# Graph attention on one core: two value blocks of a group put together, the fourth output product in another PSUM bank, the residuals moved behind the third step's logits

## The chip, the cores and the metric

One NeuronCore of a Trainium2 chip runs the whole problem. The metric is the device time of one execution in microseconds: 617.13 us is the median of three runs of the kernel before (617.01 to 617.89). Lower is better.

## The reference

64 graphs of 128 nodes with 384 features, 12 heads of 32 features, everything in float32:

```python
q = (x @ Wq.T).reshape(B, N, 12, 32); k = (x @ Wk.T)...; v = (x @ Wv.T + bv)...
a = einsum('bnhd,bmhd->bhnm', q, k) * 384**-0.5 + adj[:, None]
a = where(all(a == 0, axis=-1)[..., None], -inf, a)
a = nan_to_num(softmax(a, axis=-1))
o = einsum('bhnm,bmhd->bnhd', a, v).reshape(B, N, 384) @ Wo.T + bo
x = layernorm(x + o)
```

## The kernel before

Four graphs are one group, so there are 16 groups. The 384 features are three chunks of 128, that is, of four heads. A unit is one chunk of one graph (its four heads, 128x512 numbers), so a group has three chunks of four units. Each engine has its own program, in an order written out by hand, and semaphores join them. `bodies` gives each engine a first group, a body for g = 1, a loop over g = 2 to 14, a body for g = 15, and one for the end. The bodies are the same code with flags (`prev2`, `prev`, `cur`, `nxt`) that tell whether groups g-2, g-1, g and g+1 exist.

One pass of the body has three steps s = 0, 1, 2. TensorE (`body` of `pe`) does in every step: the value products of one chunk of an older stage (`values`, line 834), the scores of chunk s of group g (`scores`, line 813), a first half of projections, the transposes of the probabilities of the chunk of the step before (`transposes`, line 822), and a second half of projections. The projections are those of q and k (line 777), of v (line 787) and the output product (`project_out`, line 797). Every projection is split into three float32r products, of which each is one matmul for each chunk of 128. They use the full 128x128 array. `scores` contracts over 32 partitions, four heads beside each other in rows of the array. `values` has 32 output rows for each head, four heads beside each other in columns of the array. Each block of `scores` or of `values` has 32 matmuls.

The value products of chunk 1 of group g-1 stand in step 0, those of chunk 2 in step 1, and those of chunk 0 of group g itself in step 2. All three go into one PSUM bank, `ps_oT`. ScalarE reads the bank (`round_oT`, line 366) into the high part `oT_hi`, then VectorE subtracts (`low_oT`, line 514) for the low part `oT_lo`, and only then may the next value block overwrite the bank.

PSUM has eight banks: four `ps_scores` (they hold the scores, and later the transposed probabilities), `ps_oT`, and three `ps_proj`. The projections go round the three. The output products of the four graphs use `ps_proj` 2, 0, 1 and 2 again (`OUT_BANK`). The fourth therefore waits until VectorE has read the first (`residual` of graph 0, line 544), which stands before the logits of step 2 for that reason.

VectorE does, in each step, the low part of the value products, then sixteen operations that make logits and their row extremes from the scores (`minus_logits`, line 473), then the row sums' inverses and masks, copies and residuals, and the layer norm. In each step, TensorE's transposes wait for the last logits (`logits_done`), because they overwrite the banks that hold the scores. ScalarE makes the exponentials (line 343), the copies of q and k (line 353) and of the transposed probabilities (`copy_probs_T`, line 359). GpSimd scales the probabilities (line 270), and SyncE issues the loads and stores.

Of the kernel before, what the change touches and what calls it, by code (L numbers as in the profile page):

```python
# [14 lines left out]
GB = 4  # L15


def graph_attention(nc, x, xT, adj, wqT, wkT, wvT, woT, bv, bo, out):
# [10 lines left out]
    A_RING, E_RING, PT_RING = 4, 12, 4  # L29
# [4 lines left out]
    with ctx:  # L34
# [119 lines left out]
        def oT_slot(g, c):  # L154

            return NC + c if c < 2 and known(g, GROUPS - 1) else c

# [169 lines left out]
        def _(act):  # L327
# [27 lines left out]
            def copy_probs_T(g, u):  # L355
                act.wait_ge(transposed, at(g, UNITS, u))
                if u % GB == 0 and not (known(g, 0) and u == 0):
                    act.wait_ge(values_done, at(g, STEPS, u // GB - 1))
                nc.scalar.copy(probs_T[:, u % PT_RING].rearrange("p h n -> p (h n)"), ps_scores[u % GB][:]) \  # L359
                    .then_inc(probs_T_done, 1)  # L360

            def round_oT(g, c, first):
                act.wait_ge(values_done, at(g, STEPS, c))
                if c == 0 and not first and not known(g, GROUPS - 1):
                    act.wait_ge(out_product, at(g - 1, GB, GB - 1))
                nc.scalar.copy(oT_hi[:, oT_slot(g, c)], ps_oT[:]).then_inc(oT_hi_done, 1)  # L366
# [44 lines left out]
            def body(g, prev2, prev, cur, nxt):  # L411
                for s in range(STEPS):
                    w = chunk_of(g, s - 2, prev, cur)
                    if w and s < 2 and (prev2 or s):
                        round_oT(*w, first=False)
# [7 lines left out]
                    if w and s == 2:  # L423
                        round_oT(*w, first=False)
# [18 lines left out]
        def _(dve):  # L443
# [68 lines left out]
            def low_oT(g, c):  # L512
                dve.wait_ge(oT_hi_done, at(g, STEPS, c))
                nc.vector.tensor_tensor(oT_lo[:, oT_slot(g, c)], ps_oT[:], oT_hi[:, oT_slot(g, c)].bitcast(F32), ALU.subtract) \  # L514
                    .then_inc(oT_lo_done, 1)
# [16 lines left out]
            def first_probs_T(u):  # L532
                dve.wait_ge(transposed, at(0, UNITS, u))
                if u >= GB:
                    dve.wait_ge(values_done, at(0, STEPS, u // GB - 1))
                nc.vector.tensor_copy(probs_T[:, u % PT_RING].rearrange("p h n -> p (h n)"), ps_scores[u % GB][:]) \  # L536
                    .then_inc(probs_T_done, 1)
# [140 lines left out]
            def body(g, prev2, prev, cur, nxt):  # L678
# [3 lines left out]
                for s in range(STEPS):  # L682
# [3 lines left out]
                    w = chunk_of(g, s - 2, prev, cur)  # L686
                    if w and s < 2 and (prev2 or s):
# [13 lines left out]
                    if w and s == 0 and not prev2:  # L701
                        low_oT(*w)
# [11 lines left out]
                    if prev and cur and s == 2:  # L714
                        residual(g - 1, 3, ps_proj[OUT_BANK[3]])
# [3 lines left out]
                    if w and s == 2:  # L719
                        low_oT(*w)  # L720
# [21 lines left out]
                    if cur and (s == 0 or s == 2):  # L742
                        inverse_of_sums(g, GB * s + 3)
                    if cur and nxt and s == 1:
                        scale_of_rows(g, GB * s + 3)
# [3 lines left out]
        def _(pe):  # L749
# [52 lines left out]
            def scores(g, c, prev):  # L802
                pe.wait_ge(qk_copied, at(g, 2 * NC, 2 * c + 1))
                if known(g, GROUPS - 1) and c == 2:

                    pe.wait_ge(probs_T_done, at(g, UNITS, GB - 1))
# [18 lines left out]
            def values(g, c, very_first):  # L825
# [3 lines left out]
                if not very_first:  # L829
                    pe.wait_ge(oT_lo_done, at(g, STEPS, c - 1))  # L830
                for b in range(GB):
                    for h in range(HC):
                        ch = (c * HC + h) * HD
                        last = pe.matmul(ps_oT[h * HD:(h + 1) * HD, b * N:(b + 1) * N], v[:, b, ch:ch + HD],  # L834
                                         probs_T[:, b, h], start=True, stop=True)
                last.then_inc(values_done, 1)

            def first_half(g, s, outs=(1, 2, 3)):
# [10 lines left out]
                if s == 2:  # L849
                    for b in outs:  # L850
                        pe.wait_ge(*((v_done, at(g, GB, b + 1)) if b < 3 else (y_done, at(g - 1, GB, 0))))
# [3 lines left out]
                        project_out(g - 1, b, ps_proj[OUT_BANK[b]])  # L855

            def second_half(g, s, nxt):
                if s == 0:
                    pe.wait_ge(qk_copied, at(g, 2 * NC, 2))
                    project_qk(g, 4)  # L860
                    pe.wait_ge(qk_copied, at(g, 2 * NC, 3))
                    project_qk(g, 5)
                if s == 1:
                    pe.wait_ge(v_done, at(g, GB, 0))
                    project_v(g, 3)
                    if nxt:
# [3 lines left out]
                        project_out(g - 1, 0, ps_proj[OUT_BANK[0]])  # L870
# [65 lines left out]
            def body(g, prev2, prev, cur, nxt):  # L936
# [9 lines left out]
                for s in range(STEPS):  # L946
                    if not nxt and s == 2:
                        scores(g, 2, prev)
                        values(g, 0, very_first=False)
                        first_half(g, 2, outs=(0, 1))  # L950
                        pe.wait_ge(logits_done, at(g, UNITS, UNITS - 1))
                        transposes(g, 1)
                        first_half(g, 2, outs=(2,))
                        values(g, 1, very_first=False)
                        first_half(g, 2, outs=(3,))
# [4 lines left out]
                    first_half(g, s)  # L960
# [3 lines left out]
                    second_half(g, s, nxt)  # L964
# [32 lines left out]
```

## Time and profile before

| | |
|---|---|
| median of three runs | 617.13 us |
| the profiled execution | 617.69 us |
| its span | 615.6 us |
| TensorE matmul busy | 604.9 us (98%) |
| VectorE busy | 556.2 us (90%) |
| ScalarE busy | 474.3 us (77%) |
| GpSimd busy | 373.1 us (61%) |
| mean granted TensorE clock | 0.998 of full speed |

The span is the time from the first to the last recorded instruction. The execution's own time is 2.1 us more than its span. Busy times overlap, so their sum means nothing. Matmuls are pipelined, and one row's length is longer than its spacing to the next: the start of a block of matmuls and the start of the block behind it give what the block costs.

### The profile page before, as it was taken

How to read it: one execution, taken by the hardware profiler on the slowest of the kernel's cores; microseconds unless marked ns; L12 is line 12 of the kernel's file. 1: busy time of each engine (PE TensorE's matmuls, PEld its weight loads, DVE VectorE, ACT ScalarE, POOL GpSimd, SP SyncE). 2: the span in 40 equal slices, each digit the busy share in tenths (PEclk: the TensorE clock that was granted, in tenths of full speed). 3: DMA queues.
4: the chain of work that ended last, by engine and by line, in shares of the span. 5: the costliest groups of instructions: out<-in, count | busy, mean ns of one | idle time of the engine just before them, and what ended most of it. 6: DMA issues, size and time to landing. Idle time of an engine off the chain costs nothing.

```text
span 615.6 us, 19088 instructions
## 1 busy us (share of the span) xinstructions
PE 604.9 (98%) x5882; PEld 533.1 (87%) x5882; DVE 556.2 (90%) x2559; ACT 474.3 (77%) x1878; POOL 373.1 (61%) x393
## 2 busy tenths in 40 slices
PE   8989999999999999999999999999999999999995
PEld 7868989898898988989889898988989889898895
DVE  5887998999899999999999989998999999999997
ACT  3988786887778878787787868877688777877891
POOL 3675664746657476583756747466574665837752
PEclk9999999999999999999999999999999999999999
DMA  8220031311303131031310313113031310313102
GB/s 273 95 70 2 13 118 45 119 51 58 113 0 119 51 112 58 0 119 51 119 51 5 118 46 119 51 52 118 0 119 51 109 62 0 119 51 104 53 2 103
DMA packets 30695, 44.99 MB, mean 73 GB/s; under 512 B 1232, under 2 KB 28368, under 8 KB 30672
## 3 DMA queue, kind: packets, MB, share of 16 engines
q1 hardware_dynamic: 30672, 44.70, 21.1%
q8 instruction: 12, 0.20, 0.1%
q14 instruction: 11, 0.09, 0.0%
HBM read 32.11 MB, written 12.58 MB: 73 GB/s over the span
## 4 chain that ended last, share of the span: by engine, by line
PE 92%; DVE 4%; ACT 2%; DMA 1%; issue 1%; SPq 0%; POOLq 0%; POOL 0%; DVEq 0%
PE ps_proj L777 30%; PE ps_proj L797 17%; PE ps_proj L787 16%; PE ps_scores L822 13%; PE ps_scores L813 8%; PE ps_oT L834 8%; DVE neg_logits L473 2%; ACT probs L343 1%; DMA wk_raw<-in_wkT 1%; DVE abs_max L481 0%; DVE row_scale L494 0%; DVE v L523 0%; SPq L189 0%; DVE probs_T L536 0%; ACT q_sb L353 0%
## 5 line engine op out<-in xcount | busy, mean ns | idle before, releaser
L343 ACT ACTIVATE probs<-neg_logits,neg_max 128x128 f32<-128x128 f32 x768 | 300.2, 404 | 96.2 <-DVE neg_max L473 96.2
L270 POOL TENSOR_TENSOR probs<-probs,row_scale 128x512 f32<-128x512 f32 x192 | 203.7, 1065 | 217.8 <-DVE row_scale L494 217.5
L473 DVE CUSTOM_DVE_ANT_0 neg_logits<-ps_scores,neg_adj 128x128 f32<-128x128 f32 x768 | 165.8, 285 | 1.5 <-PE ps_scores L813 1.2
L343 ACT ACTIVATION_READ_ACCUMULATOR probs<-neg_logits,neg_max 128x1 f32 x768 | 154.0, 201 | 0.0
L481 DVE TENSOR_REDUCE abs_max<-neg_logits 128x4 f32<-128x512 f32 x192 | 126.1, 676 | 0.0
L359 ACT COPY probs_T<-ps_scores 128x512 f32<-128x512 f32 x189 | 96.9, 602 | 16.4 <-PE ps_scores L822 16.3
L822 PE MATMUL ps_scores<-ident,probs 128*128 128x128 f32 x768 | 91.8, 273 | 1.8 <-DVE neg_max L473 1.8
L822 PEld LDWEIGHTS ps_scores<-ident,probs 128*128 128x128 f32 x768 | 86.4, 141 | 5.9 <-DVE neg_max L473 2.7
L797 PE MATMUL ps_proj<-wo_hi,oT_hi 128*128 128x384 f32 x189 | 65.9, 349 | 0.0
L797 PE MATMUL ps_proj<-wo_hi,oT_lo 128*128 128x384 f32 x189 | 64.0, 338 | 0.0
L797 PE MATMUL ps_proj<-wo_lo,oT_hi 128*128 128x384 f32 x189 | 64.0, 338 | 0.0
L473 DVE DVE_READ_ACCUMULATOR2_ANT neg_max<- 128x1 f32 x768 | 63.5, 83 | 0.0
L260 POOL TENSOR_TENSOR x_rows<-x_rows,bo_rows 128x384 f32<-128x384 f32 x60 | 58.8, 1015 | 0.0
L275 POOL TENSOR_TENSOR xT_lo<-xT_raw,xT_hi 128x512 fp32r<-128x512 f32 x45 | 57.0, 1296 | 0.0
L813 PE MATMUL ps_scores<-k_sb,q_sb 32*128 32x128 f32 x1536 | 56.3, 283 | 0.0
L813 PEld LDWEIGHTS ps_scores<-k_sb,q_sb 32*128 32x128 f32 x1536 | 47.2, 186 | 9.9 <-issue 9.5
L514 DVE TENSOR_TENSOR oT_lo<-ps_oT,oT_hi 128x512 fp32r<-128x512 f32 x48 | 33.0, 688 | 21.7 <-ACT oT_hi L366 21.7
L834 PEld LDWEIGHTS ps_oT<-probs_T,v 128*32 128x32 f32 x1536 | 39.0, 109 | 15.7 <-issue 15.0
L834 PE MATMUL ps_oT<-probs_T,v 128*32 128x128 f32 x1536 | 51.9, 276 | 0.3 <-DVE v L523 0.2
L494 DVE SCALAR_TENSOR_TENSOR row_scale<-abs_max,inv_sum 128x4 f32<-128x4 f32 x190 | 45.5, 239 | 6.3
L565 DVE TENSOR_SCALAR y<-y,mean_var,inv_std 128x384 f32<-128x384 f32 x60 | 46.1, 826 | 1.1 <-POOL inv_std L316 1.1
L787 PE MATMUL ps_proj<-wv_hi,xT_hi 128*128 128x384 f32 x192 | 46.8, 352 | 0.0
(84 smaller groups left out, 1051.3 us busy)
## 6 DMA issues: line engine op xcount, KB each, us to landing
xT_raw<-in_xT SPq DMA_DIRECT2D x15, 768.0 KB, 5.6
x_rows<-in_x SPq DMA_DIRECT2D x15, 768.0 KB, 4.6
out<-y SPq DMA_DIRECT2D x15, 768.0 KB, 3.6
adj_raw<-in_adj SPq DMA_DIRECT2D x16, 256.0 KB, 3.6
xT_raw<-in_xT SPq DMA_DIRECT2D x3, 256.0 KB, 3.5
x_last<-in_x SPq DMA_DIRECT2D x1, 768.0 KB, 6.0
out<-y_last SPq DMA_DIRECT2D x4, 192.0 KB, 2.0
wv_raw<-in_wvT SPq DMA_DIRECT2D x1, 576.0 KB, 8.0
```

Of the source, the lines that this page charges most:

```text
L260: nc.gpsimd.tensor_tensor(x_rows[:, b], x_rows[:, b], bo_rows[:], ALU.add).then_inc(bo_added, 1)
L270: nc.gpsimd.tensor_tensor(e, e, row_scale[:, u % E_RING].unsqueeze(2).to_broadcast([P, HC, N]), ALU.mult).then_inc(probs_scaled, 1)
L343: last = nc.scalar.activation(probs[:, r, h], neg_logits[:, u % A_RING, h], ACT.Exp, scale=-1.0, bias=neg_max[:, r, h:h + 1], accum_out=ex ...
L359: nc.scalar.copy(probs_T[:, u % PT_RING].rearrange("p h n -> p (h n)"), ps_scores[u % GB][:]) \
L473: last = nc.vector.tensor_tensor_reduce(out=neg_logits[:, u % A_RING, h], in0=ps_scores[h][:, b * N:(b + 1) * N], in1=neg_adj[:, b], scale ...
L481: nc.vector.tensor_reduce(abs_max[:, u % E_RING], neg_logits[:, u % A_RING], AX_X, ALU.max, apply_absolute_value=True).then_inc(abs_done, 1)
L777: last = pe.matmul(ps_proj[QK_BANK[i]][:], parts[n][0][:, kc, cols], parts[n][1][:, kc], start=(n == 0 and kc == 0), stop=(n == 2 and kc = ...
L787: last = pe.matmul(ps_proj[V_BANK[b]][:, 0:HID], x_part[:, kc, nodes], w_part[:, kc], start=(n == 0 and kc == 0), stop=(n == 2 and kc == N ...
L797: last = pe.matmul(bank[:, 0:HID], o_part[:, oT_slot(g, kc), nodes], w_part[:, kc], start=(kc == 0 and n == 0), stop=(kc == NC - 1 and n = ...
L813: last = pe.matmul(ps_scores[h][:, nodes], q_sb[head, c, nodes], k_sb[head, c, nodes], start=True, stop=True)
L822: last = pe.transpose(ps_scores[b][:, h * N:(h + 1) * N], probs[:, u % E_RING, h], ident[:])
L834: last = pe.matmul(ps_oT[h * HD:(h + 1) * HD, b * N:(b + 1) * N], v[:, b, ch:ch + HD], probs_T[:, b, h], start=True, stop=True)
```

## The change

In the passes for g = 2 to 15, the value products of chunk 0 of group g-1 are taken out of step 2 of the pass before and put at the head of step 0, directly ahead of those of chunk 1. Chunk 1 goes into `ps_proj[2]`, chunks 0 and 2 stay in `ps_oT`. The ring of transposed probabilities grows from 4 to 8 units, as two chunks are now held at once. In step 0 the pair waits for all four residuals of the older group, and the fifth q/k projection, which uses `ps_proj[2]`, waits for the low part of chunk 1. The fourth output product goes into `ps_oT` (except in the body for g = 15) and waits for the low part of chunk 2 instead of the first residual. On VectorE the first residual moves behind the logits of step 2, to the second and third. The `masked_inverse` of unit 7, which ended step 1, moves to the head of step 2 behind the wait for the scores. Step 0 has two `low_oT`, step 2 none. ScalarE's `round_oT` moves in the same way.

```diff
-    A_RING, E_RING, PT_RING = 4, 12, 4
+    A_RING, E_RING, PT_RING = 4, 12, 8
+        def oT_bank(g, c):
+            return ps_proj[2] if c == 1 and not known(g, 0) and not known(g, GROUPS - 1) else ps_oT
+        def out_bank(b, nxt):
+            return ps_oT if b == 3 and nxt else ps_proj[OUT_BANK[b]]
+        def value_chunks(g, s, prev2, prev, cur):
+            if s == 0:
+                return [(g - 1, 0), (g - 1, 1)] if prev2 and cur else [(g - 1, 1)] if prev else []
+            if s == 1:
+                return [(g - 1, 2)] if prev else []
+            return []
 # ScalarE, copy_probs_T
-                if u % GB == 0 and not (known(g, 0) and u == 0):
-                    act.wait_ge(values_done, at(g, STEPS, u // GB - 1))
+                if u == 0 and not known(g, 0):
+                    act.wait_ge(values_done, at(g - 1, STEPS, STEPS - 1))
+                if u == 2 * GB:
+                    act.wait_ge(values_done, at(g, STEPS, 0))
 # VectorE, body
-                    w = chunk_of(g, s - 2, prev, cur)
-                    if w and s < 2 and (prev2 or s):
-                        low_oT(*w)
+                    if prev2 or s:
+                        for w in value_chunks(g, s, prev2, prev, cur):
+                            low_oT(*w)
                     if cur:
                         logits_waits(g, s)
-                    if cur and s < 2 and (prev2 or s):
-                        masked_inverse(*((g, GB - 1) if s else (g - 1, UNITS - 1)))
-                    if prev and cur and s == 2:
-                        residual(g - 1, 0, ps_proj[OUT_BANK[0]])
+                    if cur and (prev2 or s):
+                        masked_inverse(*((g, GB * s - 1) if s else (g - 1, UNITS - 1)))
...
                     if prev and cur and s == 2:
-                        residual(g - 1, 1, ps_proj[OUT_BANK[1]])
-                        residual(g - 1, 2, ps_proj[OUT_BANK[2]])
+                        for b in range(3):
+                            residual(g - 1, b, out_bank(b, nxt))
...
-                    if w and s == 2:
-                        low_oT(*w)
 # TensorE, values
-                if not very_first:
+                pair = c < 2 and not known(g, 0) and not known(g, GROUPS - 1)
+                if pair:
+                    pe.wait_ge(y_done, at(g - 1, GB, GB - 1))
+                elif c == 2 and not known(g, 0) and not known(g, GROUPS - 1):
+                    pe.wait_ge(oT_lo_done, at(g, STEPS, 0))
+                elif not very_first:
                     pe.wait_ge(oT_lo_done, at(g, STEPS, c - 1))
 # TensorE, output products of step 2
-                        pe.wait_ge(*((v_done, at(g, GB, b + 1)) if b < 3 else (y_done, at(g - 1, GB, 0))))
+                        if b < 3:
+                            pe.wait_ge(v_done, at(g, GB, b + 1))
+                        elif nxt:
+                            pe.wait_ge(oT_lo_done, at(g - 1, STEPS, NC - 1))
+                        else:
+                            pe.wait_ge(y_done, at(g - 1, GB, 0))
 # TensorE, second half of step 0
+                    if prev2:
+                        pe.wait_ge(oT_lo_done, at(g - 1, STEPS, 1))
                     project_qk(g, 4)
 # TensorE, body
-                    if w := chunk_of(g, s - 2, prev, cur):
+                    for w in value_chunks(g, s, prev2, prev, cur):
                         values(*w, very_first=False)
```

## Rows read from the trace of the kernel before

**Rows 1.** The page: busy time of TensorE and VectorE, with share of the span.
```profile
PE   604.9 (98%) x5882; PEld 533.1 (87%) x5882; DVE 556.2 (90%) x2559; ACT 474.3 (77%) x1878; POOL 373.1 (61%) x393
```

**Rows 2.** Busy time by stretch: one pass of the loop, then its steps 0, 1, 2.
```profile
core 0: us, PE busy (x) PEld busy (x) DVE busy (x) ACT busy (x) POOL busy (x), PEclk, DMA share, GB/s
266.10:303.50 37.40, 37.40 (x367) 33.05 (x367) 34.55 (x160) 29.30 (x118) 23.04 (x24) 1.00 0.20 70
...
266.10:278.56 12.46, 12.46 (x117) 10.17 (x116) 11.65 (x55) 10.21 (x40) 9.06 (x9) 1.00 0.20 75
278.56:290.48 11.92, 11.92 (x126) 11.30 (x125) 10.57 (x53) 9.24 (x39) 4.39 (x5) 1.00 0.18 66
290.48:303.50 13.02, 13.02 (x126) 11.58 (x126) 12.33 (x54) 9.85 (x42) 9.59 (x11) 1.00 0.22 68
```

**Rows 3.** Waits of that first pass: engine line, waited for, us, times, longest.
```profile
DVE oT_lo L514 <- ACT oT_hi L366: 1.4, 2, 0.8
...
DVE y L544 <- PE ps_scores L813: 0.6, 1, 0.6
```

**Rows 4.** Timeline of TensorE, into step 0: start us, us, what.
```profile
302.02 0.86 PE L777 MATMUL ps_proj<-xT_hi,wq_lo 128*128 128x512 f32 x3
302.72 0.85 PE L777 MATMUL ps_proj<-xT_lo,wq_hi 128*128 128x512 f32 x3
303.50 1.08 PE L834 MATMUL ps_oT<-probs_T,v 128*32 128x128 f32 x32
304.51 1.17 PE L813 MATMUL ps_scores<-k_sb,q_sb 32*128 32x128 f32 x32
```

**Rows 5.** Timeline of TensorE, a value block cut after 16, then whole.
```profile
278.56 0.65 PE L834 MATMUL ps_oT<-probs_T,v 128*32 128x128 f32 x16
278.56 1.08 PE L834 MATMUL ps_oT<-probs_T,v 128*32 128x128 f32 x32
```

**Rows 6.** Timeline of TensorE, last group: scores directly behind projections.
```profile
586.94 0.69 PE L787 MATMUL ps_proj<-wv_hi,xT_lo 128*128 128x384 f32 x3
587.47 0.69 PE L787 MATMUL ps_proj<-wv_lo,xT_hi 128*128 128x384 f32 x3
588.09 1.17 PE L813 MATMUL ps_scores<-k_sb,q_sb 32*128 32x128 f32 x32
```

**Rows 7.** Timeline of TensorE, into step 2, and its weight loads there.
```profile
290.03 0.34 PE L797 MATMUL ps_proj<-wo_hi,oT_lo 128*128 128x384 f32 x1
290.21 0.34 PE L797 MATMUL ps_proj<-wo_lo,oT_hi 128*128 128x384 f32 x1
290.48 1.08 PE L834 MATMUL ps_oT<-probs_T,v 128*32 128x128 f32 x32
...
297.30 1.84 PEld L822 LDWEIGHTS ps_scores<-ident,probs 128*128 128x128 f32 x16
```

**Rows 8.** Timeline of ScalarE, VectorE and weight loads in step 0.
```profile
304.65 0.59 ACT L366 CAST oT_hi<-ps_oT 128x512 fp32r<-128x512 f32 x1 [0.43 <-PE ps_oT L834]
304.48 0.17 DVE L487 RECIPROCAL inv_sum<-exp_sum 128x4 f32<-128x4 f32 x1
305.27 0.69 DVE L514 TENSOR_TENSOR oT_lo<-ps_oT,oT_hi 128x512 fp32r<-128x512 f32 x1 [0.62 <-ACT oT_hi L366]
306.01 0.17 DVE L494 SCALAR_TENSOR_TENSOR row_scale<-abs_max,inv_sum 128x4 f32<-128x4 f32 x1
309.47 0.08 DVE L473 DVE_READ_ACCUMULATOR2_ANT neg_max<- 128x1 f32 x1
309.69 0.59 PEld L822 LDWEIGHTS ps_scores<-ident,probs 128*128 128x128 f32 x4
```

**Rows 9.** Timeline of VectorE in step 2.
```profile
292.25 0.16 DVE L494 SCALAR_TENSOR_TENSOR row_scale<-abs_max,inv_sum 128x4 f32<-128x4 f32 x1
292.99 0.56 DVE L544 TENSOR_TENSOR y<-ps_proj,x_rows 128x384 f32<-128x384 f32 x1 [0.58 <-PE ps_scores L813]
296.84 0.09 DVE L473 DVE_READ_ACCUMULATOR2_ANT neg_max<- 128x1 f32 x1
```

More of the change, by code:

```diff
@@ L412, in body @@
                 for s in range(STEPS):
-                    w = chunk_of(g, s - 2, prev, cur)
-                    if w and s < 2 and (prev2 or s):
-                        round_oT(*w, first=False)
+                    if prev2 or s:
+                        for w in value_chunks(g, s, prev2, prev, cur):
+                            round_oT(*w, first=False)
                     if cur:
@@ L422, in body @@
                             copy_qk(g, 3)
-                    if w and s == 2:
-                        round_oT(*w, first=False)
+                    if cur and not nxt and s == 2:
+                        round_oT(g, 0, first=False)
                     if t := chunk_of(g, s - 1, prev, cur):
@@ L700, in body @@
                                 scale_of_rows(g - 1, UNITS - 1)
-                    if w and s == 0 and not prev2:
-                        low_oT(*w)
+                    if s == 0 and not prev2:
+                        low_oT(0, 1)
                     if cur and s == 1:
@@ L714, in body @@
                     if prev and cur and s == 2:
-                        residual(g - 1, 3, ps_proj[OUT_BANK[3]])
+                        residual(g - 1, 3, out_bank(3, nxt))
                     if cur:
@@ L718, in body @@
                         scale_of_rows(g, GB * s + 1)
-                    if w and s == 2:
-                        low_oT(*w)
                     if prev and cur and s == 2:
@@ L741, in body @@
                             round_xT(g + 1, kc)
-                    if cur and (s == 0 or s == 2):
+                    if cur and (nxt or s != 1):
                         inverse_of_sums(g, GB * s + 3)
-                    if cur and nxt and s == 1:
-                        scale_of_rows(g, GB * s + 3)
             bodies(dve, first_group, body)
@@ L803, in scores @@
                 pe.wait_ge(qk_copied, at(g, 2 * NC, 2 * c + 1))
-                if known(g, GROUPS - 1) and c == 2:
+                if c == 2:
                     pe.wait_ge(probs_T_done, at(g, UNITS, GB - 1))
@@ L833, in values, with first_half @@
                         ch = (c * HC + h) * HD
-                        last = pe.matmul(ps_oT[h * HD:(h + 1) * HD, b * N:(b + 1) * N], v[:, b, ch:ch + HD],
-                                         probs_T[:, b, h], start=True, stop=True)
+                        last = pe.matmul(oT_bank(g, c)[h * HD:(h + 1) * HD, b * N:(b + 1) * N], v[:, b, ch:ch + HD],
+                                         probs_T[:, (GB * c + b) % PT_RING, h], start=True, stop=True)
                 last.then_inc(values_done, 1)
-            def first_half(g, s, outs=(1, 2, 3)):
+            def first_half(g, s, nxt, outs=(1, 2, 3)):
                 if s == 0:
@@ L949, in body @@
                         values(g, 0, very_first=False)
-                        first_half(g, 2, outs=(0, 1))
+                        first_half(g, 2, nxt, outs=(0, 1))
                         pe.wait_ge(logits_done, at(g, UNITS, UNITS - 1))
                         transposes(g, 1)
-                        first_half(g, 2, outs=(2,))
+                        first_half(g, 2, nxt, outs=(2,))
                         values(g, 1, very_first=False)
-                        first_half(g, 2, outs=(3,))
+                        first_half(g, 2, nxt, outs=(3,))
                         return
-                    if w := chunk_of(g, s - 2, prev, cur):
+                    for w in value_chunks(g, s, prev2, prev, cur):
                         values(*w, very_first=False)
                     scores(g, s, prev)
-                    first_half(g, s)
+                    first_half(g, s, nxt)
                     pe.wait_ge(logits_done, at(g, UNITS, GB * s + GB - 1))
@@ L963, in body @@
                         transposes(*t)
-                    second_half(g, s, nxt)
+                    second_half(g, s, prev2, nxt)
             bodies(pe, first_group, body)
```

16 lines of the change are left out of this document (7 added, 9 removed).

## The prediction

> **What bounds the kernel now.** I read the page first. It gives TensorE 98% of the span and VectorE 90% [rows 1], so the first question is whether anything on TensorE is a wait. The busy times by stretch answer it: one pass of the loop takes 37.40 us and TensorE is busy for all of it, at a granted clock of 1.00, in each of the three steps (12.46, 11.92 and 13.02 us); VectorE has 34.55 us of work in a pass, so 2.85 us are free [rows 2]. The loop has 13 passes of this kind. The waits of such a pass come next: none of TensorE's belongs to another engine; VectorE waits for ScalarE's high part of the value products (1.4 us in all) and for the scores of step 2 (0.6 us) [rows 3]. So only two things can move the time: fewer TensorE microseconds, or a wait that the new order puts in front of TensorE. No arithmetic is removed, so whatever is gained lies in the spacing at the borders between blocks of matmuls, and that I read from the timeline, start to start.
>
> **The borders.** Three matmuls of a q/k projection start 0.70 us after the three before them (302.02 to 302.72), but a value block behind them starts 0.78 us later (302.72 to 303.50): entering a value block costs 0.08 us. The block itself costs 1.01 us (303.50 to 304.51) [rows 4]. Cut in the middle, the block shows 16 matmuls in 0.65 us and 32 in 1.08 us, so 16 more take 0.43 us and 32 take 0.86 us at the block's own pace [rows 5]. Leaving a value block for another kind of work therefore costs 1.01 - 0.86 = 0.15 us. Behind output products, whose matmuls are spaced 0.18 us (290.03 to 290.21), the value block starts 0.27 us after the last (290.48): an entry of 0.09 us [rows 7]. Scores directly behind projections, as the new step 2 has them, stand in the last group: 0.53 us is the spacing of three v matmuls (586.94 to 587.47), and the scores come after 0.62 us (588.09): an entry of 0.09 us as well [rows 6].
>
> **Part 1, the value blocks (TensorE).** In each pass one value block leaves step 2 and joins another.
> - Removed from step 2: an entry 0.09 and a block with its exit 1.01, together 1.10 us.
> - Added to step 2: the scores' own entry behind projections, 0.09 us. Leaving the scores costs the same after either predecessor, because nothing of that border changes.
> - Added to step 0: 32 matmuls at the block's pace, 0.86 us, if the second block follows the first without a border.
> - Net: 1.10 - 0.09 - 0.86 = 0.15 us less for each pair. With the hundredths of rounding I take 0.14 us.
>
> The pairs are those of groups 1 to 14, made in the passes for g = 2 to 15: 14 pairs, 14 x 0.14 = 2.0 us. No row shows two value blocks behind each other in two banks, so this is the term to bound. If the second block has the border of any other (1.01 us in place of 0.86), the net is 1.10 - 0.09 - 1.01 = 0, and the gain is nothing. On the other side, if the scores' entry in step 2 also went away, it would be 0.24 us for each pair, 3.4 us. I take the nearest row, the inside of the block: the second block has the same shape and operands, and differs only in the bank. A bank change between projections costs nothing in the trace (every q/k product changes the bank and the spacing stays 0.70 us, as in rows 4). The extra semaphore waits between the two blocks are long satisfied; I put them at 0, and at most at the 0.15 us that the whole border costs.
>
> The row inside the block against the border behind it (0.43 us for 16, then 0.15 us extra) [rows 4, 5] is where a page bears on the case. The Trainium skill, page "TensorEngine Tiling (Array Packing)", section "Key Properties", says that changing the tiling mode, and not just the tile, drains TensorE. By that rule a second value block, same mode, has no drain, and the sum stays 2.0 us; were each new bank also a drain, it would be 0.
>
> **Part 2, the chain in front of the transposes of step 0.** This is the wait that can take the gain back. With T0 the start of the values (303.50), the chain before is: values end T0+1.08 [rows 5]; ScalarE's high part starts T0+1.15; VectorE's low part T0+1.77, its mask T0+2.51, and the last of the logits' rows starts at T0+5.97 and ends at T0+6.05; the first weight load of the transposes is at T0+6.19 [rows 8]. The margin is 0.14 us, with the semaphore's own way in it: thin. In the new order the second value block ends 0.86 us later, and everything hung on it does too: high part T0+2.01, low part T0+2.63, logits ended T0+6.91. TensorE reaches the transposes 0.86 us later as well, T0+7.05. The margin stays 0.14 us, so I cost this at nothing. The cover is that the first pair of roundings is out of the way: the first high part runs T0+1.15 to 1.74, before the second is wanted at T0+2.01; the first low part runs T0+1.77 to about 2.46, before T0+2.63. VectorE has to be free at T0+1.77. Before, it finished step 2 at T0+1.15 (304.48 + 0.17) [rows 8], and Part 3 makes that T0+0.98.
>
> **Part 3, step 2 on VectorE.** With T2 the start of step 2 (290.48): before, VectorE was free at 292.41 (292.25 + 0.16), waited 0.58 us for scores that stood behind the value block, did the first residual at 292.99 (0.56 us long, the next operation 0.48 us behind its start, at 293.47), and ended the logits at 296.93 [rows 9]. Now the scores come 1.01 us earlier, VectorE's own tail of step 1 (T2+1.93, the moved mask in it) is what is late, and the logits, 296.93 - 293.47 = 3.46 us, end at T2+5.39. TensorE's first weight load of the transposes was at T2+6.82 [rows 7] and is now at T2+5.82: a margin of 0.43 us, against 0.37 before. The residuals are the next question. The first residual no longer gates the fourth output product, whose new bank is free since step 1. The q/k products of the next group wait for the second and third residual: at 0.48 us each behind T2+5.39 the second is done at T2+6.4 and the third at T2+6.9, and TensorE wants them at about T2+7.6 (behind the transposes) and later. The fourth residual comes behind one reduction and one scale, near T2+8.3, and the new pair wants it at T2+12.0. VectorE's end of step 2: 304.65 - 1.06 (earlier logits) + 0.48 (the residual now behind them) - 0.60 (no low part) = 303.47, or T2+12.99. The new step 2 is 13.02 - 1.00 = 12.02 us long, so that is T0+0.97.
>
> **Part 4, the rest.** The mask of unit 7 runs at the same time as before, so GpSimd's scaling of that unit and its low part of the next x behind it do not move. Step 0 gives GpSimd's scaling of unit 11, the inverse deviations and the four bias additions 0.86 us later, like TensorE. On SyncE's queue the store of a pass comes later with them, and the load of x comes with the fourth residual, which is no later than now: no queue has TensorE behind it. ScalarE loses a rounding in step 2 and does it in step 0 in a gap. Its wait for the ring of transposed probabilities is met by value blocks that are done before. The first group, g = 1 and the last third step keep their order. All of this I put at 0.
>
> **The sum.** Step 0 12.46 + 0.86, step 1 11.92, step 2 13.02 - 1.00: 37.26 against 37.40 us. Times 14: 2.0 us. The profiled execution, 617.69 us with a span of 615.6, would become 615.7 with a span of 613.6. It stands 0.56 us above the median of the runs; the same 2.0 us from 617.13 give 615.1, and I say 615.2 us, a gain of 0.3%.
>
> **The rivals.**
> - *No border is saved (0 us).* The second value block pays 1.01 us, because of its bank or of the waits ahead of it. For it: no row shows the pair. Against it: projections change banks at an even spacing, and other borders cost the same with one wait or three. Time 617.1, from 616.0 if part of the border stays. Chance 0.17.
> - *Slower: both low parts run behind each other in front of the logits of step 0.* If VectorE reaches the first low part late, the second starts late, the logits of step 0 with it, and TensorE stands at the transposes. Point from which it decides: the first low part has 0.17 us to spare and the transposes 0.14 us, and the gain would cover another 0.14, so VectorE's arrival at T0+1.77+0.45 = T0+2.2 turns the gain into a loss. If it arrives only with the second high part (T0+2.63), the delay is one low part, 0.61 us, less 0.14: 0.47 us in each of 14 passes, 6.6 us less the 2.0 gained: 621.7 us. For it: the margin of 0.14 is thin [rows 8], and VectorE is 90% busy [rows 1]. Against it: my arrival is T0+0.97. A page speaks for it too: the Trainium skill, "TensorEngine Tiling (Array Packing)", section "PSUM Bottleneck", says that tiling speeds up TensorE but not the reading of PSUM, which may become the bound. Here one rounding (0.59 us) and one subtraction (0.69 us) [rows 8] are each shorter than a value block (0.86 us), which speaks against it. Chance 0.08.
> - *Part 1 holds and the scores' entry goes too*: 3.4 us, 613.7. For it: only that borders are known to a hundredth and vary in kind. Chance 0.05.
>
> **How the numbers follow.** The forecast has the remaining 0.70. Within 0.2% is 1.23 us, about what a measurement of this kernel can tell from no change. Faster: the forecast, nearly all, and the 3.4 us case, together 0.72. Same: the rival without a gain and a little of the forecast's edge, 0.20. Slower 0.08. The range goes from 614.2 (half way to the best case) to 617.4 (no gain, with the spread of the runs); what it leaves out is mostly the slower rival.
>
> **What would show it.** In the profile after: passes of 37.26 us with TensorE busy throughout; in step 0 one value block of 64 matmuls that lasts 1.08 + 0.86 = 1.94 us, with the scores 1.87 us behind its start (2.02 would be the first rival); no value block in step 2, the scores 0.09 us behind the projection's spacing; VectorE's 0.58 us wait for the scores of step 2 gone, and a longer wait for ScalarE's high part in step 0. The forecast is wrong if TensorE or its weight loads show a wait for the logits in front of the transposes of step 0, or if the low part of chunk 1 starts later than 0.62 us behind its high part.

## The result, and the profile after

The changed kernel takes 614.12 us (median of six runs, 613.77 to 614.54), the kernel before 617.59 us (median of six): a ratio of 0.9943, with a 95% interval of 0.9932 to 0.9955. That is 3.5 us less (2.8 to 4.2 by the interval). I had forecast 615.2 us, which is 2.0 us less than the 617.13 of the first three runs, and a range from 614.2 to 617.4: the result lies just below it.

Busy time by stretch (columns as in [rows 2]), kernel after: two passes of the loop, then steps 0, 1 and 2 of the first.

```profile
263.33:300.49 37.16, 37.16 (x367) 33.02 (x366) 34.56 (x160) 29.40 (x118) 23.09 (x24) 1.00 0.20 70
300.49:337.66 37.17, 37.17 (x368) 33.03 (x367) 34.57 (x160) 29.41 (x118) 23.09 (x24) 1.00 0.20 70
263.33:276.65 13.32, 13.32 (x149) 11.04 (x148) 12.14 (x56) 10.76 (x41) 9.08 (x9) 1.00 0.23 85
276.65:288.57 11.92, 11.92 (x126) 11.30 (x126) 10.66 (x54) 9.31 (x39) 4.47 (x5) 1.00 0.18 66
288.57:300.49 11.92, 11.92 (x94) 10.68 (x93) 11.76 (x53) 9.33 (x40) 9.54 (x11) 1.00 0.20 58
```

A pass takes 37.16 us where it took 37.40 [rows 2]: 0.23 to 0.24 us less, and 14 times that is 3.2 to 3.4 us, nearly the whole gain. TensorE is still busy for all of a pass at a granted clock of 1.00. Step 1 is what it was. Step 0 grew by 0.86 us, as forecast. Step 2 shrank by 1.10 us (13.02 to 11.92), and I had forecast 1.00. So the miss sits in step 2.

Timeline of TensorE, kernel after: the value pair of step 0, then the end of step 1 and the head of step 2, then the last output product and the transposes.

```profile
300.49 1.08 PE L852 MATMUL ps_oT<-probs_T,v 128*32 128x128 f32 x32
301.39 1.06 PE L852 MATMUL ps_proj<-probs_T,v 128*32 128x128 f32 x32
302.38 1.17 PE L825 MATMUL ps_scores<-k_sb,q_sb 32*128 32x128 f32 x32
...
288.12 0.34 PE L809 MATMUL ps_proj<-wo_hi,oT_lo 128*128 128x384 f32 x1
288.30 0.34 PE L809 MATMUL ps_proj<-wo_lo,oT_hi 128*128 128x384 f32 x1
288.57 1.17 PE L825 MATMUL ps_scores<-k_sb,q_sb 32*128 32x128 f32 x32
289.67 0.44 PE L809 MATMUL ps_proj<-wo_hi,oT_hi 128*128 128x384 f32 x1
289.95 0.34 PE L809 MATMUL ps_proj<-wo_hi,oT_lo 128*128 128x384 f32 x1
...
294.29 0.34 PE L809 MATMUL ps_oT<-wo_lo,oT_hi 128*128 128x384 f32 x1
294.46 1.91 PE L834 MATMUL ps_scores<-ident,probs 128*128 128x128 f32 x16
```

The second value block starts 0.90 us behind the first, and the scores 1.89 us behind the pair's start (1.88 in the pass before), where two separate blocks have 2 x 1.01. Then the output products of step 2. From the second (289.95) to the transposes (294.46) there are 26 spacings in 4.51 us, 0.1735 us each. The one at the end of step 1 still has 0.18 us (288.12 to 288.30). In the kernel before, the same rows of step 2 were:

```profile
292.60 0.45 PE L797 MATMUL ps_proj<-wo_hi,oT_hi 128*128 128x384 f32 x1
292.88 0.34 PE L797 MATMUL ps_proj<-wo_hi,oT_lo 128*128 128x384 f32 x1
...
297.29 0.34 PE L797 MATMUL ps_proj<-wo_lo,oT_hi 128*128 128x384 f32 x1
297.47 1.91 PE L822 MATMUL ps_scores<-ident,probs 128*128 128x128 f32 x16
```

There it is 4.59 us for the same 26, 0.1765 us each. The 27 output products take 4.87 us before and 4.79 after (292.60 to 297.47, 289.67 to 294.46), in every pass of the loop. These are the same matmuls on the same engine at the same granted clock, and together they take 0.08 us less. An average spacing of 0.1765 us I call wide here, one of 0.1735 us close.

The chain in front of the transposes of step 0, kernel after (ScalarE, VectorE and weight loads).

```profile
301.73 0.59 ACT L385 CAST oT_hi<-ps_oT 128x512 fp32r<-128x512 f32 x1 [0.54 <-PE ps_oT L852]
302.51 0.59 ACT L385 CAST oT_hi<-ps_proj 128x512 fp32r<-128x512 f32 x1 [0.20 <-PE ps_proj L852]
301.28 0.17 DVE L506 RECIPROCAL inv_sum<-exp_sum 128x4 f32<-128x4 f32 x1
302.35 0.69 DVE L533 TENSOR_TENSOR oT_lo<-ps_oT,oT_hi 128x512 fp32r<-128x512 f32 x1 [0.90 <-ACT oT_hi L385]
303.13 0.69 DVE L533 TENSOR_TENSOR oT_lo<-ps_proj,oT_hi 128x512 fp32r<-128x512 f32 x1
307.34 0.08 DVE L492 DVE_READ_ACCUMULATOR2_ANT neg_max<- 128x1 f32 x1
307.55 0.59 PEld L834 LDWEIGHTS ps_scores<-ident,probs 128*128 128x128 f32 x4
```

From T0 = 300.49: VectorE is free at T0+0.96 (forecast T0+0.97), the second low part starts at T0+2.64 (T0+2.63), the logits end at T0+6.93 (T0+6.91), and the weight load comes at T0+7.06 (T0+7.05). The chain moved as one piece [rows 8].

### The profile page after: what moved, and what is told of

Its sections match the earlier page's. It is cut to its first block, busy times and chain, and to the rows that moved or that the text cites. A ratio compares the mean times of both kernels' runs of the same rounds, so it can differ in the third digit from the quotient of the medians.

```text
span 611.9 us, 19112 instructions
## 1 busy us (share of the span) xinstructions
PE 601.7 (98%) x5882; PEld 532.3 (87%) x5882; DVE 556.9 (91%) x2559; ACT 475.7 (78%) x1878; POOL 374.0 (61%) x393
## 4 chain that ended last, share of the span: by engine, by line
PE 92%; DVE 4%; ACT 2%; issue 0%; DMA 0%; POOLq 0%; POOL 0%; SPq 0%; DVEq 0%
PE ps_proj L789 30%; PE ps_proj L799 16%; PE ps_scores L834 14%; PE ps_proj L809 13%; PE ps_scores L825 8%; PE ps_oT L852 5%; PE ps_oT L809 4%; PE ps_proj L852 2%; DVE neg_logits L492 2%; ACT probs L359 1%; DVE abs_max L500 0%; DMA xT_raw<-in_xT 0%; DVE row_scale L513 0%; DVE v L543 0%; PE ps_proj L771 0%
## 5 line engine op out<-in xcount | busy, mean ns | idle before, releaser
L359 ACT ACTIVATION_READ_ACCUMULATOR probs<-neg_logits,neg_max 128x1 f32 x768 | 150.8, 196 | 0.0
L809 PE MATMUL ps_proj<-wo_hi,oT_hi 128*128 128x384 f32 x147 | 51.4, 350 | 0.0
L809 PE MATMUL ps_proj<-wo_hi,oT_lo 128*128 128x384 f32 x147 | 49.5, 337 | 0.0
L809 PE MATMUL ps_proj<-wo_lo,oT_hi 128*128 128x384 f32 x147 | 49.5, 337 | 0.0
L533 DVE TENSOR_TENSOR oT_lo<-ps_oT,oT_hi 128x512 fp32r<-128x512 f32 x34 | 23.5, 691 | 25.1 <-ACT oT_hi L385 25.1
L789 PE MATMUL ps_proj<-xT_hi,wk_hi 128*128 128x512 f32 x141 | 44.3, 422 | 0.6 <-ACT xT_hi L392 0.5
L799 PE MATMUL ps_proj<-wv_hi,xT_lo 128*128 128x384 f32 x192 | 43.9, 337 | 0.0
```

The lines of the kernel that those rows point to most:

```text
L359: last = nc.scalar.activation(probs[:, r, h], neg_logits[:, u % A_RING, h], ACT.Exp, scale=-1.0, bias=neg_max[:, r, h:h + 1], accum_out=ex ...
L789: last = pe.matmul(ps_proj[QK_BANK[i]][:], parts[n][0][:, kc, cols], parts[n][1][:, kc], start=(n == 0 and kc == 0), stop=(n == 2 and kc = ...
L799: last = pe.matmul(ps_proj[V_BANK[b]][:, 0:HID], x_part[:, kc, nodes], w_part[:, kc], start=(n == 0 and kc == 0), stop=(n == 2 and kc == N ...
L809: last = pe.matmul(bank[:, 0:HID], o_part[:, oT_slot(g, kc), nodes], w_part[:, kc], start=(kc == 0 and n == 0), stop=(kc == NC - 1 and n = ...
```

## The experiments

All times are medians. The runs are from several chips; the kernel before, run beside each of them, took 617.38 to 617.75 us, so a difference from the changed kernel's 614.12 is good to some 0.2 us. "Pass" is one pass of the loop in the profile.

**The scores between the two value blocks of step 0.** Edit (TensorE; on VectorE the second low part stands behind the logits):

```diff
-                    for w in value_chunks(g, s, prev2, prev, cur):
+                    pair = value_chunks(g, s, prev2, prev, cur)
+                    if s == 0 and prev2:
+                        pe.wait_ge(probs_T_done, at(g - 1, UNITS, 2 * GB - 1))
+                    for w in pair[:1]:
                         values(*w, very_first=False)
                     scores(g, s, prev)
+                    for w in pair[1:]:
+                        values(*w, very_first=False)
```

> The changed kernel with the scores of step 0 between the two value blocks, so that the pair has its border back and nothing else of TensorE's order changes; the second low part stands behind the logits. Theory (the pair is worth one border, 0.14 us a pass): values 1.01 + scores 1.10 + values 1.01 = 3.12 us against 2.98, 14 passes, 2.0 us more than the changed kernel, 616.1 us, with the output products of step 2 still at 0.173 us. Rival (the pair saves nothing and the gain is all in step 2): 614.1 us.

Measured: 616.19 us, 2.07 us above the changed kernel, and a pass of 37.30 us. The output products of step 2 stayed at 4.79 us. The pair is worth 0.14 us a pass, as the sum had it. It is not the whole gain.

This run also tells whether TensorE stands unseen in front of the transposes of step 0. Its scores come 0.87 us earlier (1.01 us behind the start of the first block instead of 1.88), so the logits are done long before they are wanted. The last of the logits, and the first weight load of the transposes:

```profile
307.99 0.08 DVE L492 DVE_READ_ACCUMULATOR2_ANT neg_max<- 128x1 f32 x1
309.21 1.90 PEld L836 LDWEIGHTS ps_scores<-ident,probs 128*128 128x128 f32 x16
```

The logits end 1.14 us before the load, where the changed kernel has 0.13. Yet the q/k block in front of the transposes takes 4.30 us (305.14 to 309.44), as it does in the changed kernel (266.31 to 270.61). So no wait is hidden there.

**Only that low part behind the logits, the pair kept.** In `body` of VectorE, `low_oT(g - 1, 1)` goes behind the four `minus_logits` of step 0.

> The changed kernel with the low part of chunk 1 in step 0 moved behind the logits: the logits start as soon as the scores are there and the transposes' room grows from 0.12 to some 0.4 us. Theory (TensorE never waits in front of the transposes, so room is worth nothing): 614.1 us, a pass of 37.16 us. Rival (part of the border in front of the transposes is a wait too short to be named): up to 0.1 us a pass less, 612.7 us.

Measured: 614.06 us, a pass of 37.17 us. The move of the low part in the experiment above is not what its 2.07 us come from. But the transposes got no more room by it, so neither the theory nor the rival was put to the test here. VectorE, in step 0 of this run (T0 = 300.56):

```profile
303.94 0.16 DVE L513 SCALAR_TENSOR_TENSOR row_scale<-abs_max,inv_sum 128x4 f32<-128x4 f32 x1 [0.84 <-PE ps_scores L827]
```

Without the second low part VectorE waits 0.84 us for the scores. This mask, which stands directly ahead of the logits, starts at T0+3.38, in the changed kernel at T0+3.39 (303.88). It starts 1.50 to 1.51 us behind the start of the scores in the kernel before (304.51 to 306.01), in the changed kernel (302.38 to 303.88), in this one and in the one above. So in step 0 it is the scores that start the logits, and not the low part ahead of them.

**The pair alone: fourth output product back in `ps_proj[2]`, first residual ahead of the logits.**

```diff
-            return ps_oT if b == 3 and nxt else ps_proj[OUT_BANK[b]]
+            return ps_proj[OUT_BANK[b]]
 # TensorE: the fourth output product waits for y_done(g - 1, 0) again
 # VectorE, step 2: residual(g - 1, 0, ...) ahead of minus_logits again
```

> The changed kernel with the fourth output product back in ps_proj[2], behind the first residual, which stands ahead of the logits of step 2 again; the value pair stays. Theory A (the order of TensorE's blocks carries the whole gain: 0.14 us of borders and 0.08 us of closer output products in a pass): the 27 output products of step 2 stay at 0.173 us, 4.79 us in all. VectorE is late by its residual: logits start at T2+2.41 and end at T2+5.87, the transposes' weight load wants T2+5.74, so a stall of some 0.15 us in each of 14 passes, 616.2 us (614.1 if it is hidden). Rival B (the closer output products come from the new bank or the new wait): they are back at 0.177 us, 4.87 us, and the time is 615.2 us plus a stall.

Measured: 617.57 us (ratio 0.9999, 0.9990 to 1.0009). Nothing is left of the gain. Timeline of TensorE, VectorE and the weight loads in its step 2 (start 365.02):

```profile
366.12 0.44 PE L811 MATMUL ps_proj<-wo_hi,oT_hi 128*128 128x384 f32 x1
366.40 0.34 PE L811 MATMUL ps_proj<-wo_hi,oT_lo 128*128 128x384 f32 x1
...
370.73 0.34 PE L811 MATMUL ps_proj<-wo_lo,oT_hi 128*128 128x384 f32 x1
371.12 1.96 PE L836 MATMUL ps_scores<-ident,probs 128*128 128x128 f32 x16
...
366.77 0.16 DVE L513 SCALAR_TENSOR_TENSOR row_scale<-abs_max,inv_sum 128x4 f32<-128x4 f32 x1
367.05 0.56 DVE L562 TENSOR_TENSOR y<-ps_proj,x_rows 128x384 f32<-128x384 f32 x1
370.90 0.09 DVE L492 DVE_READ_ACCUMULATOR2_ANT neg_max<- 128x1 f32 x1
...
371.11 1.73 PEld L836 LDWEIGHTS ps_scores<-ident,probs 128*128 128x128 f32 x16 [0.36 <-issue]
```

The output products are close here too (366.40 to 370.73 is 25 spacings in 4.33 us, 0.173 us), with the old bank and the old wait. So neither the bank nor the wait makes them close (rival B). VectorE, too, has its residual ahead of the logits as in the kernel before, so its order does not make them close either. But the logits end at 370.99 (370.90 + 0.09), which is T2+5.97 and not T2+5.87, late by the residual. The transposes come 0.39 us behind the last output product where 0.17 is the spacing: 0.21 us of standing, and 0.05 us more in a transposes block of 1.71 us. Together that is 0.26 us in 13 of the 14 passes, some 3.4 us, where theory A had 0.15 us a pass and 616.2 us. The pair and the spacing are earned and given back. The new bank and the moved residual earn nothing themselves; they keep what the value blocks earn.

**All residuals behind the logits, but the old bank.** As above without the last line.

> The changed kernel with the fourth output product back in ps_proj[2], so that it waits for the first residual, and all residuals still behind the logits of step 2. Theory (the new bank is what lets the residuals go behind the logits): the first residual ends at T2+5.8, the fourth product is wanted at T2+4.3, a stall of 1.5 us in each of 14 passes, 21 us, 635 us. Rival (the wait is hidden): 614.1 us.

Measured: 636.93 us, a pass of 38.78 us. The waits of that pass (engine line, waited for, us, times, longest):

```profile
PEld ps_proj L809 <- DVE y L562: 1.6, 1, 1.6
PE ps_proj L809 <- DVE y L562: 1.3, 1, 1.3
```

1.62 us a pass, near the 1.5 expected. The move of the residual needs the bank.

**Scores ahead of the value block in step 2 of the kernel before.** The scores also get the wait for the copies of the transposed probabilities that stands in the last group alone before.

```diff
-                    if w := chunk_of(g, s - 2, prev, cur):
-                        values(*w, very_first=False)
+                    w = chunk_of(g, s - 2, prev, cur)
+                    if w and s < 2:
+                        values(*w, very_first=False)
                     scores(g, s, prev)
+                    if w and s == 2:
+                        values(*w, very_first=False)
```

> The kernel before with the scores ahead of the value block in step 2 instead of behind it. Theory A1 (each block of scores or values between flips the spacing of the output products behind it, so two leave it as it was): spacing 0.177 us, block 4.87 us, time 617.6 us, no change. Rival A2 (only the scores directly behind output products, or a value block directly ahead of them, make the next ones close): spacing 0.173 us, block 4.79 us, 1.1 us less, 616.5 us.

Measured: 617.56 us (ratio 1.0001); the output products take 4.87 us, wide. It does not matter which of the two blocks stands directly ahead of them.

**Four value matmuls behind the scores of step 2 of the changed kernel.** The matmuls are those of one graph's four heads (eight in the trace), into `ps_oT`, in front of `first_half(g, 2, nxt)`.

> The changed kernel with four more value matmuls (one graph's four heads, into ps_oT, overwritten later) between the scores and the output products of step 2. Each theory has the border and the matmuls themselves: 0.09 + 0.11 + 0.14 = 0.34 us a pass, 14 or 15 passes, 4.8 us. Theory A1 (parity of blocks): the output products fall back to 0.177 us, another 0.08 us a pass, 620.0 us. Rival A2 (the missing value block ahead of the scores decides): they stay at 0.173 us, 618.9 us. The trace of step 2 tells it directly.

Measured: 620.22 us. Timeline of TensorE there:

```profile
291.95 1.17 PE L825 MATMUL ps_scores<-k_sb,q_sb 32*128 32x128 f32 x32
293.05 0.43 PE L991 MATMUL ps_oT<-probs_T,v 128*32 128x128 f32 x8
293.40 0.44 PE L809 MATMUL ps_proj<-wo_hi,oT_hi 128*128 128x384 f32 x1
293.68 0.34 PE L809 MATMUL ps_proj<-wo_hi,oT_lo 128*128 128x384 f32 x1
...
294.39 0.34 PE L809 MATMUL ps_proj<-wo_lo,oT_hi 128*128 128x384 f32 x1
294.57 0.34 PE L809 MATMUL ps_proj<-wo_hi,oT_hi 128*128 128x384 f32 x1
```

The spacing is back at 0.178 us (293.68 to 294.57 is five spacings), and the 27 products take 4.87 us. A second block between, small as it is, takes the close spacing away. Its own cost is 0.35 us: 1.10 + 0.35 from the scores to the output products.

**The same four matmuls in step 1**, between the scores and the v projections, into `ps_proj[1]`.

> The changed kernel with four more value matmuls (into ps_proj[1], overwritten by the first v product) between the scores and the v projections of step 1. Each theory has 0.34 us for them in each of 15 passes, 5.1 us. Theory A1 (a block of scores or values flips the spacing of all 384-column matmuls behind it): the 27 v matmuls go from 0.173 to 0.177 us, 4.87 us in place of 4.79, and the time is 620.4 us. Rival A2 (only the output products do this): they stay at 4.79 us, 619.2 us. What the run also tells: the spacing of v3 behind the transposes. If the transposes flip too, v3 and the first output product become close (0.173); if they always leave the wide spacing, these stay at 0.177.

Measured: 619.73 us, a pass of 37.50 to 37.53 us. The 27 v matmuls take 4.79 to 4.80 us, and v3 and the first output product, behind the transposes, are as wide as before. In the passes with 4.80 us the block opens at the wide pace (0.53 us for three, 320.08 to 320.61) and then goes over to the close one (0.52 us, 320.61 to 321.13). So "every scores or values block flips whatever comes behind it" falls for v, except for its first few matmuls. Steps 1 and 2 differ in what stands ahead of these blocks: 512-column q/k products in step 1, 384-column products at the wide spacing in step 2.

**The first output product behind the scores of step 2, next to the other three.** `project_out(g - 1, 0, ...)` leaves `second_half`, and `first_half(g, 2, nxt, outs=range(4))` has it.

> The changed kernel with the first output product of a group moved from the end of step 1 to behind the scores of step 2, next to the other three. Theory A1 (the spacing of 384-column matmuls is set by the blocks since the transposes: slow directly behind them, flipped by each block of scores or values): v3 stays at 0.177 us, all 36 output products are at 0.173 us, 0.03 us less in a pass, 0.4 us in all, 613.7 us; the trace shows it, the time hardly. Rival (it belongs to the product, not to its place): the first output product stays at 0.177 us, 614.1 us.

Measured: 614.08 us, a pass of 37.15 us, with one block of 36 output products in 6.35 us, all close. The spacing belongs to the place, not to the product. No gain that can be told from the changed kernel's 614.12.

The last group, which has fewer projections, shows output products behind one value block alone. First the kernel before, then the changed kernel:

```profile
598.21 0.33 PE L797 MATMUL ps_proj<-wo_hi,oT_lo 128*128 128x384 f32 x1
...
599.42 0.34 PE L797 MATMUL ps_proj<-wo_lo,oT_hi 128*128 128x384 f32 x1
...
597.81 0.33 PE L809 MATMUL ps_proj<-wo_hi,oT_lo 128*128 128x384 f32 x1
...
599.02 0.34 PE L809 MATMUL ps_proj<-wo_lo,oT_hi 128*128 128x384 f32 x1
599.29 1.08 PE L852 MATMUL ps_oT<-probs_T,v 128*32 128x128 f32 x32
...
600.58 0.34 PE L809 MATMUL ps_proj<-wo_hi,oT_lo 128*128 128x384 f32 x1
...
604.99 0.34 PE L809 MATMUL ps_scores<-wo_lo,oT_hi 128*128 128x384 f32 x1
```

In the kernel before the products ahead of the value block are wide (595.41 to 596.65, seven spacings in 1.24 us) and those behind it close (598.21 to 599.42 is seven spacings in 1.21 us, 0.173 us). In the changed kernel those ahead are close (597.81 to 599.02, again 1.21 us), directly behind transposes, and those behind are wide (600.58 to 604.99 is 25 spacings in 4.41 us, 0.176 us). So between output products one block changes the spacing in either direction: it does not make them close as such.

**An extra subtraction of 0.6 us on VectorE ahead of the first low part of step 0.** The result goes into a buffer that nobody reads.

> The changed kernel with one more VectorE subtraction of the first value block's bank (into a spare buffer) ahead of the first low part of step 0, to measure how much room the chain in front of the transposes has. Theory (the chain has 0.12 to 0.14 us of room, then each further delay is TensorE's): the second low part starts at about T0+3.07 instead of T0+2.64, the logits end 0.43 us later, TensorE stalls 0.3 us in each of 14 passes, 4.2 us, 618.3 us. Rival (the room is larger than the rows say): 614.1 us.

Measured: 615.03 us. Timeline of VectorE, weight loads and TensorE there (T0 = 301.49):

```profile
303.35 0.69 DVE L708 TENSOR_TENSOR y_last<-ps_oT,oT_hi 128x512 f32<-128x512 f32 x1 [0.90 <-ACT oT_hi L385]
304.56 0.68 DVE L533 TENSOR_TENSOR oT_lo<-ps_proj,oT_hi 128x512 fp32r<-128x512 f32 x1
308.60 0.08 DVE L492 DVE_READ_ACCUMULATOR2_ANT neg_max<- 128x1 f32 x1
...
308.81 0.64 PEld L838 LDWEIGHTS ps_scores<-ident,probs 128*128 128x128 f32 x6 [0.31 <-issue]
...
308.81 1.96 PE L838 MATMUL ps_scores<-ident,probs 128*128 128x128 f32 x16
```

The second low part starts at T0+3.07, as expected, and the weight loads come at T0+7.32 instead of T0+7.06. But the matmuls of the transposes start at T0+7.32 instead of T0+7.28. Two things pay the delay of 0.43 us. The logits wait for the scores anyway: their first operation comes at T0+3.73 (305.22) instead of T0+3.47 (303.96), 0.26 us later, so 0.17 us are gone there. And the loads run 0.22 us ahead of the matmuls (307.55 and 307.77 in the changed kernel). What reaches TensorE is 0.04 us, and 0.05 in a longer transposes block, not 0.3. The chain had 0.39 us of room where I gave it 0.12 to 0.14.

**All three value blocks of a group in step 1.** `value_chunks` returns three chunks for s = 1 and none for s = 0, the banks are `ps_oT`, `ps_proj[2]` and `ps_proj[1]`, and the ring holds 12 units.

> The changed kernel taken one step further: the value products of all three chunks of a group in one block at the head of step 1, into ps_oT, ps_proj[2] and ps_proj[1]; the v projections and output products go round the banks from ps_proj[0] and ps_proj[1], and the ring of transposed probabilities holds 12 units. Theory (each value block that joins another saves one border): another 0.14 us a pass, 14 passes, 2.0 us less than the changed kernel, 612.1 us, if the spacing of v and output products stays (an even number of borders as before). Rival (three high and low parts ahead of the logits of step 1 make VectorE late, logits end at T1+7.8 against weight loads at T1+8.4, and the copies of v behind them hold the banks): 614 us or more.

Measured: 624.87 us, a pass of 37.97 us. The triple takes 2.76 us (three blocks apart would take 3.03), so both its borders are saved. But at the start of step 0:

```profile
304.84 0.86 PE L792 MATMUL ps_proj<-xT_lo,wq_hi 128*128 128x512 f32 x3
306.57 1.17 PE L830 MATMUL ps_scores<-k_sb,q_sb 32*128 32x128 f32 x32 [0.86 <-ACT q_sb L374]
```

The scores wait for ScalarE's copy of the q that was produced just ahead of them. The value blocks had covered it. The rival had the direction, but not the cause: in step 1 the v products and the transposes take their usual 4.79 and 1.66 us, so VectorE is not late there.

**The triple with other cover**: the third q/k projection ahead of the scores of step 0, the fifth ahead of its transposes.

> The three-chunk value block of e8_triple with cover for ScalarE's copy of q: the third q/k projection stands ahead of the scores of step 0, the fifth ahead of the transposes, and on VectorE the low part of chunk 0 stands behind the logits of step 1. Theory (in e8_triple TensorE stood 0.93 us in every pass in front of the scores of step 0, which wait for the copy of q that the value block had covered): this wait goes, a pass is 37.16 - 0.14 = 37.0 us, 612.1 us; VectorE and ScalarE come about 1 us later into step 1, so up to 0.2 us a pass may be lost in front of its transposes, 614.9 us. Rival (the triple block itself is what costs): 620 us or more.

Measured: 641.20 us. Now the fifth waits 1.3 us in a pass for ScalarE's copy of k, which stands behind the exponentials of a unit in ScalarE's order, and step 2's output block with the wait behind it is 5.2 us. The rival (the block itself costs) is not borne out, as the triple is again 2.76 us, but the forecast of 612 us was far off: I had moved TensorE's order without ScalarE's. Whether an order of all engines exists in which the triple pays is open.

## Why the prediction was right or wrong

- **Part 1, the value pair: right.** Forecast 0.14 us a pass and 2.0 us in all; the pair is 1.88 to 1.89 us in the trace (1.87 forecast), and breaking it up costs 2.07 us. The rival in which no border is saved is refuted. The drain rule of the Trainium skill ("TensorEngine Tiling (Array Packing)", "Key Properties"), by which a change of the tiling mode, and not just of the tile, drains TensorE, puts no drain between two value blocks, and the trace agrees: the second block, in another bank, starts 0.90 us behind the first, where a block with its border costs 1.01.
- **Part 1, the term that was missing.** This is the step that failed. I put step 2 at 13.02 - 1.00 us, as if only the entry and the block went, and wrote "Leaving the scores costs the same after either predecessor". The border does (1.10 us); what is behind it does not. The 27 output products, at no change in the sum, went from 4.87 to 4.79 us, 0.08 us a pass, 1.1 us in all, and step 2 shrank by 1.10 us. I had read their spacing in the one place where they stood and taken it for a property of the matmul. The rows to doubt it were there: in the last group of the kernel before, the output products behind a value block alone are 0.173 us apart (598.21 to 599.42). My best-case rival had nearly the size (3.4 us, 613.7), but by luck: it had a vanished entry, and the entry is still there (288.30 to 288.57, 0.27 us). What sets the spacing inside the engine stays open.
- **Part 2, the chain of step 0: right in its times, wrong in its links and its price.** All starts came within 0.02 us. But I had hung the logits on the second low part, and they hang on the scores; both moved by nearly the same 0.87 us, so the times came out right by luck. The 0.14 us that I called the room was hardly any: 0.13 us also pass between the logits' end and the load where TensorE stands for it. The room is the 0.17 us of the wait for the scores and the 0.22 us of the loads' lead. So the slower rival was dearer in my text than on the chip: a delay of 0.43 us in the second low part cost 0.9 us in all, where my expectation of that experiment said 4.2.
- **Part 3, step 2: right, and more important than I made it.** The logits ended at T2+5.29 (forecast T2+5.39), and the margin to the weight load was the 0.43 us of the forecast (293.86 to 294.29). The first residual behind the logits is what leaves TensorE room; with it ahead, the gain is gone.
- **The sum.** 14 x (0.14 + 0.08 + 0.01) = 3.2 us, of the 3.3 us by which 14 passes are shorter in the trace. The 0.01 us is the q/k block behind the scores of step 0 (4.31 to 4.30 us). The forecast had the first term. Its 615.2 us also started from 617.13 us; from the 617.59 of all six runs the same 2.0 us give 615.6.

## What to carry to other kernels

Put blocks of one tiling of the array next to each other where nothing else depends on their order: here each border saved was 0.14 us. Before a block is moved away, list whose latency it covered: the same edit taken one step further uncovered a copy and ended 7 us above the kernel before. When a dense stretch is costed by start-to-start spacing, read the spacing of the same matmul in more than one place; a change of under 2% in it over 27 matmuls was 0.08 us a pass, more than half of what the saved border was worth.

## What the runs showed of the hardware

- 384-column float32r matmuls stood at 0.1765 or 0.1735 us on average, mostly for a whole block, at the same granted clock (1.00). Where output products came behind 384-column products at the wide spacing with one block of scores or values between, they were close (the changed kernel, the pair alone, the split pair, 36 in one block). With two blocks between, they were wide (the kernel before, scores first, the four extra matmuls). Behind close ones with one block between, they were wide (the last group of the changed kernel).
- That is not the whole rule. In the loop v3 was wide directly behind the transposes, but in the changed kernel's last group the output products directly behind transposes were close. The v matmuls of step 1 were close with two blocks ahead of them, and with three they were wide in the first few spacings at most. In the kernel before, the last 27 output products are close for the first seven spacings behind the second (604.36 to 605.57, 1.21 us) and wide from there on (605.57 to 608.75, 18 in 3.18 us), with no other work between. What in the engine makes this is open.
- From the last logits' end to the first weight load that waits for it was 0.13 us where TensorE stood for it (in the kernel with the extra subtraction: the last row of the logits starts at 308.60 and is 0.08 us long, the load starts at 308.81). In the changed kernel it was 0.13 us as well.
- Weight loads ran 0.22 us ahead of their matmuls into the transposes of step 0, and that lead worked as room: a load held back by 0.26 us moved its matmul by 0.04 us (the extra subtraction).
